# A decoder block on one core: the expert layer in one pass by expert, against projections by expert and scans by batch

### Which function is being tuned?

```python
x = rms_norm(hidden_states, norm_w)
scores = softmax(x @ Wg.T); rw, sel = top_k(scores, 2); rw = rw / rw.sum(-1)
# every (batch, expert) has its own sequence: the tokens of the batch that chose the expert, in order
q = swish(xe @ Wq.T)                       # one Wq for all experts
k = swish(xe @ Wk[e].T); v = xe @ Wv[e].T; f = xe @ Wf[e].T
g = log_sigmoid(f) / 8; slot = 1 - exp(g); G = cumsum(g)
# per sequence and head, with decay, causal:
ok = exp(G) * ((q k^T * tril) (slot * exp(-G)))
qv = softmax(ok);  qvg = qv * exp(G)
ov = ((qvg (slot * exp(-G))^T) * tril) v
out = sum over the two chosen experts of rw * ov
result = x + rms_norm(out, gnorm_w) @ Wo.T
```

### What was edited?

The expert part is split in two and both are ordered by a second list scheduler, `ExpertPlan`, which inherits `Plan` and gives PSUM banks too.

Projections by expert: the 21 padded tiles as before, but only `x`, the products with Wk and Wf (`pkf`, one 512-wide product in two halves of K), Wv (`pvx`), the log-sigmoids and k's swish. The three results, 768 wide, go to DRAM (`kd_d`).

Scans by batch: when all 21 are written, POOL gathers the 224 slots of each batch, sorted by expert, as two tiles of 112 (`gk`; 16 tiles in all). Nothing is padded and no state leaves a batch, so only the second tile of a batch (`j`) takes in a state. The query is not scattered any more: it stays in SBUF (`yq`), and a one-hot product with `W` (built on POOL from slot positions) brings it, already transposed, into slot order (`qTx`). Another product with `W` (`inf`) gives each slot's row in `kd_d`, token, weight and expert, from which DVE builds the masks of the batch (`msk`). At the end a product with a weighted one-hot matrix (`cb`) adds the two experts' results, and norm, Wo product and store follow per batch (`fs`, `fn`, `fT`, `fo`, `fin`, `out`) inside the same order. `o_d`, its gathers and the closing loop are gone.

The scattered row is 256 wide, not 512, `xs_d` is cleared in 7 transfers, and the scatter no longer waits for the query (`v_q`).

```diff
-        add("P", ("scatter", b), 2.1, r + 5, before + [("V", ("q2m", b))])
+        add("P", ("scatter", b), 2.1, r + 5, before)
...
+class ExpertPlan(Plan):
+    LAG = {"T": 0.15, "V": 0.1, "A": 0.2, "P": 0.12, "S": 2.5}
+    TOKENS = 8
+    LANDS = {"gx": 2.3, "gk": 2.6}
...
+        for t in range(NT):
+            r = 20 * t
+            add("P", ("gx", t), 1.0, r - 80, [("T", ("x", t - RX))])
+            add("T", ("x", t), 0.5, r - 40, [("P", ("gx", t)), ("T", ("pvx", t - 2))], ("A", ("x", t)))
+            add("A", ("x", t), 0.37, r - 40, [("T", ("x", t))])
+            add("T", ("pkf", t), 1.5, r, [("A", ("x", t)), ("V", ("ls", t - 2))], ("V", ("kk", t)))
+            add("T", ("pvx", t), 0.8, r, [("T", ("pkf", t))], ("V", ("ls", t)))
+            add("A", ("sp", t), 2.0, r, [("T", ("pkf", t))])
+            add("V", ("ls", t), 1.15, r, [("A", ("sp", t)), ("T", ("pvx", t)), ("S", ("kd", t - RD))])
+            add("A", ("sig", t), 0.42, r - 10, [("V", ("ls", t))])
+            add("V", ("kk", t), 0.41, r - 10, [("A", ("sig", t))])
+            add("S", ("kd", t), 1.0, r, [("V", ("kk", t))])
+        for b in range(NB):
+            r = 40 * b + 150
+            add("P", ("W", b), 1.9, r, [("T", ("qTx", b - RQ))], at=4.0)
+            add("T", ("inf", b), 1.2, r, [("P", ("W", b))], ("V", ("msk", b)), at=70.0 if b else 0.0)
+            add("V", ("msk", b), 2.9, r, [("T", ("inf", b))])
...
+        for n in range(NH):
+            b, j = n // 2, n % 2
+            r = 1000 + 100 * n
+            mask, kv = ("V", ("msk", b)), ("P", ("gk", n))
+            add("P", ("gk", n), 1.0, r - 300, [("S", ("kd", NT - 1)), mask, ("T", ("ovx", n - RK)), ("T", ("stx", (n - RK) // 2)),
+                                               ("A", ("es", n - RK))])
+            add("T", ("kTx", n), 0.5, r - 20, [kv, ("T", ("at", n - 2))], ("A", ("kTx", n)))
...
+            add("T", ("at", n), 0.5, r - 10, [("A", ("kTx", n)), ("A", ("qTx", b)), ("T", ("okx", n - 2))], [("V", ("am", n))] * 2)
...
+            add("V", ("okx", n), 0.85, r - 40, [("T", ("okx", n)), ("A", ("dec", n))])
+            add("A", ("e", n), 1.0, r - 40, [("V", ("okx", n))])
+            add("P", ("qg", n), 0.75, r - 40, [("A", ("e", n)), ("T", ("qgT", n - 2))])
...
-            for stage, t in tiles:
...
+            for stage in xorder["T"]:
...
+                    for i in range(2):
+                        off = e.snap(regs[t], min_val=0, max_val=(NE - 1) * WC)
+                        last = mm(ps[:, bk, 0:512], xsT[:, r, 128 * i:128 * i + 128], wm[:, bass.ds(off + i * 768, 512)],
+                                  i == 0, i == 1)
...
+                    for k in range(2):
+                        mm(ps[:, bk, 16:240], r4[:, k, t, 3:4].to_broadcast([S, 128]), W[:, t % RQ, k, :], k == 0, k == 1)
+                    for i in range(2):
+                        for k in range(2):
+                            last = mm(ps[0:S, bk, 4 * i:4 * i + 4], W[:, t % RQ, k, S * i:S * i + S], r4[:, k, t, :],
+                                      k == 0, k == 1)
...
+                        last = mm(ps[:, bk, 224 * i:224 * i + 224], yq[:, t, 128 * i:128 * i + 128], W[:, t % RQ, 2, :])
...
+                    mm(ps[0:S, bk, 0:256], tcm[:, b, j, :], kv[:, t % RK, 256:512]).then_inc(t_G, 1)
...
+                    for i in range(2):
+                        for h in range(2):
+                            p = slice(64 * h, 64 * h + 64)
+                            last = mm(ps[0:S, bks[h], S * i:S * i + S], kTx[p, r, i, :], qTs[p, b % RQ, i, S * j:S * j + S])
...
+                    for i in range(2):
+                        if j:
+                            mm(ps[0:S, bk, 128 * i:128 * i + 128], qTf[:, b % 2, i, :], hz[:, b % 2, i, :], True, False)
+                        for h in range(2):
+                            w = slice(64 * (2 * i + h), 64 * (2 * i + h) + 64)
+                            last = mm(ps[0:S, bk, w], am[:, r, h, i, :], si[:, r, w], not j, not j or h == 1)
...
+                        last = mm(ps[0:S, bk, 0:256], wc[:, t, i, :], oo[:, (2 * t + i) % 4, :], i == 0, i == 1)
...
+                    for h in range(4):
+                        w = okb[:, r, 64 * h:64 * h + 64]
+                        last = e.activation(w, w, ACT.Exp, bias=s4[:, h:h + 1], accum_out=s4[:, 4 + h:5 + h])
+                    last.then_inc(a_e, 1)
...
+                elif what == "gk":
+                    if t == 0:
+                        for i in range(RD):
+                            e.wait_ge(d_kd[i], 16 * len(range(i, NT, RD)))
```

More of the change, by code:

```diff
@@ L34 @@
     TOKENS = 2
+    LANDS = {}
+    ENGINES = "TVAP"
     def __init__(self):
         self.parts, self.end, self.units = {}, {}, []
-        self.order = {e: [] for e in "TVAP"}
+        self.order = {e: [] for e in self.ENGINES}
         self.slot, self.held = {}, {}
@@ L170, in ready @@
             at = max(at, min(token))
+        if n == 2:
+            when = {j: t for t, j in free}
+            pairs = [(max(when[j], when[j + 1]), j) for j in range(7) if j in when and j + 1 in when]
+            if not pairs:
+                return None, None
+            t, j = min(pairs)
+            return max(at, t), [j, j + 1]
         if stage[0] == "st":
@@ L215, in run @@
     def run(self):
-        clock = {e: 0.0 for e in "TVAP"}
+        clock = {e: 0.0 for e in self.ENGINES}
         while self.parts:
@@ L276, in decoder_kernel @@
         turn = {u: n for n, u in enumerate(units)}
-        tiles = expert_plan()
+        xplan = ExpertPlan(plan.last)
+        xorder, xslot = xplan.order, xplan.slot
         ps = root.enter_context(nc.psum_tensor("ps", [128, 8, 512], f32))
@@ new lines, in decoder_kernel @@
+        etr = G("etr", [128, 3, NT])
+        rwt = G("rwt", [S, NB])
+        W = G("W", [S, RQ, 3, 2 * S])
+        inf = G("inf", [S, NB, 8])
+        sg1 = G("sg1", [128, NB])
+        idk = G("idk", [S, NB, 2], i32)
+        mc = G("mc", [S, NB, 2, S])
+        tcm = G("tcm", [S, NB, 2, S])
+        trm = G("trm", [S, NB, 2, S])
+        wc = G("wc", [S, NB, 2, S])
+        frow = G("frow", [128, NB, S])
+        flb = G("flb", [S, NB])
+        kv = G("kv", [S, RK, 768])
+        qTs = G("qTs", [128, RQ, 2, 2 * S])
@@ L470, in freed @@
                 return (v_bdq, v_fo)[i], 1
-            return v_rt, R_INC * k + 14
+            if what == "route":
+                return v_rt, R_INC * k + 14
+            return {
+                "x": (a_xT, i + 1), "pkf": (v_kk, i + 1), "pvx": (v_ls, 2 * i + 2), "inf": (v_mk, 4 * i + 3),
+                "qTx": (a_qT, i + 1), "kTx": (a_kT, i + 1), "G": (a_dec, 2 * i + 2), "at": (v_am, i + 1),
+                "okx": (v_ok, 2 * i + 1), "siT": (a_siT, i + 1), "qgT": (a_qgT, i + 1), "tm": (v_tm, i + 1),
+                "ovx": (v_oo, 2 * i + 2), "R": (a_dre, i + 1), "stx": (v_hz, i + 1), "cb": (v_fn, NB + i + 1),
+                "fT": (a_fT, NB + i + 1), "fo": (v_fin, NB + i + 1)}[what]
         blk = root.enter_context(nc.Block())
@@ L730, in _ @@
             e.load(regs, eti[0:1, :])
[L731 to L739 removed]
+            for stage in xorder["T"]:
+                what, t = stage
+                bks, r = xslot[stage], t % 2
+                bk = bks[0]
+                b, j = t // 2, t % 2
+                for before in xplan.held[stage]:
+                    e.wait_ge(*freed(before))
+                if what == "x":
+                    e.wait_ge(d_xs[t % RX], 16 * (t // RX + 1))
+                    tr(ps[:, bk, 0:128], xs[:, t % RX, 0:128], 128)
+                    tr(ps[:, bk, 128:256], xs[:, t % RX, 128:256], 128).then_inc(t_xT, 1)
+                elif what == "pkf":
@@ L1296, in _ @@
                     e.activation(sq[:, :], sq[:, :], ACT.Exp).then_inc(a_q, 1)
-            v2 = lambda a: a.rearrange("p (h n) -> p h n", h=2)
-            for stage, t in tiles:
-                r = t % 2
-                if stage == "x":
+            for stage in xorder["A"]:
+                what, t = stage
+                r, b, j = t % 2, t // 2, t % 2
+                if what == "x":
                     if t >= 2:
-                        e.wait_ge(t_proj, t - 1)
+                        e.wait_ge(t_pv, t - 1)
```

917 lines of the change are left out of this document (469 added, 448 removed).

### What does the profiler show before the change?

The page is one execution under the profiler, slowest core; times in us unless marked ns, Lnnn a source line. Parts: engine busy times, 40 slices in busy tenths (PEclk is TensorE's granted clock), DMA queues, the critical chain, the costliest instruction groups (busy, mean ns, idle before and its releaser), DMA issues.

```text
span 632.5 us, 14136 instructions
## 1 busy us (share of the span) xinstructions
PE 524.9 (83%) x5165; PEld 408.3 (65%) x5165; DVE 357.9 (57%) x1223; ACT 264.4 (42%) x683; POOL 182.1 (29%) x263
## 2 busy tenths in 40 slices
PE   3987989889899988787524999999999999987255
PEld 3775766576666656565412688888888888877133
DVE  5554574656655646735343466675757666574233
ACT  1122314344352524343312465756666565652131
POOL 7332021151413122312114232323232332212450
PEclk9997999999999989997856899999999999998655
DMA  8842799950403030100002010101111010000131
GB/s 216 182 112 74 294 378 295 351 147 3 100 3 100 2 77 1 32 3 30 31 15 81 18 44 26 51 25 43 34 30 48 26 51 26 18 11 17 53 94 37
DMA packets 29605, 50.22 MB, mean 79 GB/s; under 512 B 3105, under 2 KB 16577, under 8 KB 29538
## 3 DMA queue, kind: packets, MB, share of 16 engines
q1 hardware_dynamic: 25810, 38.31, 20.9%
q0 software_dynamic: 3728, 11.01, 5.8%
HBM read 27.29 MB, written 22.02 MB: 78 GB/s over the span
## 4 chain that ended last, share of the span: by engine, by line
PE 45%; DVE 6%; issue 5%; ACT 3%; DMA 1%; POOL 1%; DVEq 0%; ACTq 0%; POOLq 0%
PE ps L573 39%; PE ps L576 7%; DVE jnk L946 1%; ACT pT L1253 1%; DMA xs<-xs_d,idg 1%; DMA xs_d<-y,idu 1%; DVE xbo L1221 0%; ACT qgT L1365 0%; DVE fin L1217 0%; DVE dr L1130 0%; DVE fin L1212 0%; DVE tm L1176 0%; DVE q L935 0%; DVE sq L993 0%; POOL xs_d L1451 0%
## 5 line engine op out<-in xcount | busy, mean ns | idle before, releaser
L1253 ACT ACTIVATE pT<-ps 125x672 f32<-125x672 f32 (+1 forms) x96 | 61.3, 666 | 80.4 <-PE ps L573 80.4
L946 DVE CUSTOM_DVE_ANT_0 jnk<-ps,mkb 112x375 f32<-112x375 f32 x128 | 66.3, 543 | 20.5 <-PE ps L573 20.3
L573 PE MATMUL ps<-wm,xsT 128*128 x168 | 66.0, 524 | 2.7 <-ACT xsT L1305 2.7
L573 PEld LDWEIGHTS ps<-wm,xsT 128*128 128x128 f32 x168 | 30.2, 200 | 19.4 <-issue 18.1
L1475 POOL TENSOR_SCALAR ss<-ss 128x256 f32<-128x256 f32 x21 | 8.5, 407 | 102.4 <-ACT ss L1327 102.4
L1184 DVE TENSOR_TENSOR oo<-ps,sm 128x256 f32<-128x256 f32 x21 | 8.9, 425 | 49.9 <-PE ps L573 49.9
L573 PE MATMUL ps<-xnT,wqk 128*128 128x112 f32 x256 | 34.4, 293 | 0.9 <-ACT xnT L1236 0.9
L573 PEld LDWEIGHTS ps<-xnT,wqk 128*128 128x128 f32 x256 | 33.1, 208 | 2.7 <-issue 1.8
L573 PE MATMUL ps<-cxT,cqT 32*112 32x375 f32 x256 | 28.8, 517 | 7.3 <-ACT pT L1253 4.0
L573 PE MATMUL ps<-mkT,idb 125*125 125x336 bf16 x128 | 25.5, 324 | 10.1 <-DVE mxz L946 4.1
L573 PE MATMUL ps<-q,cxT 32*125 32x112 f32 x768 | 31.0, 292 | 0.0
(11 more groups left out here) (236 smaller groups left out, 1363.3 us busy)
## 6 DMA issues: line engine op xcount, KB each, us to landing
xs_d<-zer SPq DMA_DIRECT2D x14, 1024.0 KB
wm<-in_wmoe SPq DMA_DIRECT2D x8, 768.0 KB, 11.4
cxT<-in_ctxT SPq DMA_DIRECT2D x32, 93.8 KB
cx<-in_ctx SPq DMA_DIRECT2D x8, 375.0 KB
o_d<-oo SPq DMA_DIRECT2D x21, 128.0 KB, 1.7
mki<-in_mask SPq DMA_DIRECT2D x8, 164.1 KB
mti<-in_maskT SPq DMA_DIRECT2D x8, 164.1 KB
wqk<-in_wqk SPq DMA_DIRECT2D x2, 512.0 KB, 4.6
```

Of the source, the lines that this page charges most:

```text
L573: return e.matmul(o, l, r, start=start, stop=stop)
L946: e.tensor_tensor_reduce(jnk[:, j % 2, :], ps[0:S, bk, 0:NK], mkb[:, b % 2, :], 1.0, -3e38, ALU.add, ALU.max, mxz[:, n % 2, 0, c:c + 1]).t ...
L1253: e.activation(pT[0:w, n % RP, 2 * i:2 * i + 2, 0:m], ps[0:w, b0:b1 + 1:b1 - b0, 0:m], ACT.Exp).then_inc(a_pT, 1)
```

### How fast was the old version?

| | us |
|---|---|
| median of three runs (lowest, highest) | 637.57 (636.41, 637.93) |
| profiled execution | 634.34 |
| its span, first to last instruction | 632.5 |
| mean granted TensorE clock | 0.921 of full |

### What happened to the run time?

Change in run time: -12.2%.

| | before | changed kernel |
|---|---|---|
| median us (lowest, highest) | 637.75 (636.41, 638.21) | 559.59 (557.26, 561.60) |
| profiled execution, its span | 634.34, 632.5 | 558.03, 555.5 |

Four runs of each; the ratio is 0.8776, 95% interval [0.8732, 0.882]. The forecast was 560.0, in 533 to 597.

What follows compares the result with a forecast made beforehand. PE was taken to bound the expert part: start 339.0, projections 70, seam 10, scans 121 plus 3 for the clock, drain 10, last store 2.35 give span 555.4, profiled 557.2, median 560; range 533 to 597.

Steps and rivals of the forecast that it cites:

- start: Everything before the first projection: attention stays, the smaller clearing and scatter gain nothing; 339.0 us, bounds 2 us either way.
- projections: The 21 expert tiles at 2.91 us of PE each, plus index products, query transposes, clock and stalls: 70 us, to 409.0.
- seam: From last projection to first scan transpose, the gather waits for all tiles in DRAM: 10.0 us, bounds 8 to 13.
- rival (b): Scans better packed: at and tm at 0.45, PE 0.97 full, seam 8; 547 us, range 530 to 545, chance 0.13.
- sum of 109.5 us: PE work in the scans: eight batches 116.6 us, less what was done earlier; at 0.905 full it takes 121 us.
- 3 for the clock: Start of the projections: PE at 0.54 of full clock for 7 us after the routing's idle end, about 3 us lost.
- at and tm: Scan groups of four 64-row products on two array halves: 0.5 us each, between serial 0.89 and parallel 0.30.
- The rule on draining: Skill rule that changing tiling mode drains TensorE: at and tm would add 10 us, 570 instead of 560; left out.
- Drain: Last chain after the last okx: some 12 us, PE's 4 already counted, so 8, and 2 for the clock.
- 2 for the clock: Lower PE clock in the last chain after the scans: 2 us added to the drain's 8.
- (a): Rival: handing over between engines, not PE, sets the scan's pace; 579 to 590 us, range 575 to 605, chance 0.25.
- (c): Rival: small gaps in the scan hold PE at 1.2 GHz; about 677 us, range above 640, chance 0.05.

Runs made afterwards that it cites:

- e4: Changed kernel with the expert scheduler's planned costs set to those of the trace, same instructions in another order: 549.48 us, ratio 0.8606.
- e12: e7 with scan ranks moved and fourteen idle products ahead of the read of the experts' numbers, three behind: 541.38 us, ratio 0.8483.
- e7: Changed kernel with e4's costs, e6's idle products (some altered) and `W` from the sixth batch on behind the first gathers: 545.16 us, ratio 0.853.
- e5: Changed kernel with idle products on PE before stages that wait at the seam and in the drain: 558.40 us, ratio 0.8721.
- e1: Changed kernel with at and tm products issued one row half after the other instead of alternating: 562.02 us, ratio 0.8757.
- e8: Changed kernel with the scan's 64-row products run over all 128 rows, values left out: 566.00 us, ratio 0.8847.
- e2: Changed kernel with six buffers instead of four for the gathered rows (`kv`): 558.71 us, ratio 0.877.
- e6: e5 with further idle products at the end of attention and before the first projection: 554.72 us, ratio 0.8694.

### Why was the prediction right, point by point?

The time was right to 0.4 us and the mechanism held. That it was so close is luck: four terms were off by more than 1 us and cancelled (start +2.4, projections -6.8, seam +1.1, scans and drain +3.4), and of the 3.2 us from profiled time to median 1.6 came.

**What bounds it.** That PE pays per tile and per batch, and that it would be about 0.9 full, held: 109.49 of the scan's 119.43 us, 0.917, against the 0.905 of attention. That the two shares are alike is luck too, since the share belongs to the order: the same instructions in e4's had 0.96, near rival (b)'s 0.97. The sum of 109.5 us held by two errors that nearly cancel. `at` and `tm` cost 5.7 us more (below), and PE made the index products of five batches in the seam, not of two, so that three times some 1.5 us, 4.6, fell out of the scan. e12's scan of 109.5 us is not that sum without a gap: PE is busy 105.38 of it.

**Projections, 70 forecast, 63.2 measured, the largest miss.** 2.80 a tile against 2.91 makes 2.3 us. The term "3 for the clock" was too large: by 345 us the clock was at 1.00, and the stretch 338 to 345, at 0.62, lay partly ahead of the first projection. Stalls, taken as 2, were none (55.00 of 55.00). ACT, 45.9 of 55 us, stayed below PE, as argued.

**Seam, 10.0 forecast, 11.06 measured.** From the last value product to the last swish were 3.1 (2.9 forecast), and the gather's 4.0 was right (411.56 to 415.64). Between them are 3.9, where 0.3 + 2.8 were forecast. The write itself was right (2.9 in e7); what the sum lacks is 0.9 from its landing to the gather's start. The clock cost the 3 us that were put down for it (0.67 over the 9.4 us from 415.64 on), but not because of a hole: PE waited only 1.8 us in the seam, and with idle products between the same index products it kept 1.00 (e5, 410 to 420).

**at and tm, 0.5 forecast.** 0.575, and 0.1 at the door: 0.68, 32 x 0.18 = 5.7 us more PE work than summed. The reason given, two halves of the rows side by side in turn, fell with e1; why 64 rows are cheaper than 128 stays open.

**The rule on draining.** e8 and the changed kernel show a hold-up of about 0.1 us on entering a half-row group, and up to 0.09 in a lone group's own price. "TensorEngine Tiling (Array Packing)" of the Trainium skill, Tiling Modes, says that a change of the mode drains TensorE. The trace agrees, with these numbers. 32 x 0.1 = 3.2 us, or 6 with the 0.09, not the 10 of the prediction's estimate, which charged 0.16 both ways.

**Drain, 12 from the last product to the last residual add and 2 for the clock, 17.4 measured.** PE fell to half clock and the chain's links on PE took about twice as long; e5 to e7 give 4.1 us back by keeping PE busy. "2 for the clock" was half of what it cost; the other 1.3 us are not traced to a step.

**Rivals.** (a) The buffers were no bound (e2), but the remark that planned costs differ from the rows was the best lead in it: 10 us, not 20 or more. (c) did not come: after its first 10 us no 10 us of the scan were under 0.90. Its price of 677 doubles the scan's 121 us, not the 109.5 that it names; those give 667. The start was 2.4 us later than forecast; in the nine kernels with this attention and no idle products in it the first projection starts at 338.7 to 343.7, so that is the spread of executions.

### What carries over to other kernels?

When a scheduler writes the order, read its costs back from the first trace: planning a transpose at 0.5 us that takes 0.2 cost 1.2 to 1.4% of this kernel (by ratio, by median), with the same instructions in another order. In this kernel's last chain PE mostly waited and was granted half clock; idle products there gave 4.1 us back. They must start with the wait and end before it: ahead of the first gather they lost 3.7 us in e6, and where e12 won them back, the next wait took most of the gain. When the chain of waits names one of two conditions that end together, take that one away before believing it.

### What did the runs show of the hardware that was not expected?

Four products of 64 rows and 112 columns take 0.575 us whether or not the halves of the rows alternate, and 0.82 over 128 rows; the group ahead of them pays about 0.1, and two such groups in a row take 0.49 each. The granted clock fell to 0.58 in 410 to 420 us though PE waited only 1.8 of the seam's 11 us, between small products. With idle products PE kept a granted clock of 1.00 from 400 to 420 us (e6), where the same stages' waits had left it at 0.79. The one-hot products on POOL, a comparison of 112 x 224 with a number per row, took 1.66 us for two.
